# Second differences of convolution taps on TensorE, and a new order of the opening, in a two-layer graph kernel

## The diff under test

VectorE still makes the first differences. The second differences and the sums are made by TensorE: it adds up in PSUM the product of the identity with one tap and of the negative identity (`neg`, made by VectorE) with another, in fp32, up to four blocks of 128 columns in a bank. ScalarE copies a bank to `w_hi`, VectorE subtracts to `w_lo`, and the bank is free again. Two blocks of first differences go through PSUM in the same way. GpSimd splits one group of plain taps. The opening of every engine has a new order; in `own_conv` the loops over `p` and `z` change places.

```diff
-        own_z = stretch_b[:].rearrange("p (z f k o) -> p z f k o", z=2, f=2, o=P)
-        sum_z = sb("sum_z", [P, S0 + S1, P])
+        neg = sb("neg", [P, P])
...
+            def own_weights(k, out):
+                first = i = 4 * k
+                while i < first + 4:
+                    (z, f), t = divmod(i // A0, 2), i % A0
+                    count = min(A0 - t, first + 4 - i)
+                    c = out[:, (i - first) * P:(i - first + count) * P].rearrange("p (k o) -> p k o", o=P)
+                    pe.matmul(c, ident[:], own_f[:, f, 1 + 2 * t:2 * (t + count):2, :], start=True, stop=False)
+                    last = pe.matmul(c, neg[:], own_f[:, f, 2 * (z + t):2 * (z + t + count) - 1:2, :], start=False, stop=True)
+                    i += count
+                last.then_inc(own_turned, 1)
+
+            def own_rest(f, out):
+                pe.matmul(out.rearrange("p (k o) -> p k o", o=P), ident[:], own_f[:, f, 2:2 + 2 * AT:2, :],
+                          start=True, stop=True).then_inc(rest_turned, 1)
+
+            def sum_weights(k, out):
...
+                    pe.matmul(c, ident[:], taps[:, 2 + 4 * t:4 * (t + count) - 1:4, :], start=True, stop=False)
+                    a = 4 * (t + half)
+                    last = pe.matmul(c, neg[:], taps[:, a:a + 4 * count - 3:4, :], start=False, stop=True)
...
             pe.wait_ge(ident_ready, 1)
-            keep_busy(12)
-            aggregate(0, 0)
+            keep_busy(28, bank[7])
+            aggregate(0, 0, graphs=(0,))
+            keep_busy(3, bank[6])
+            aggregate(0, 0, graphs=(1,))
+            keep_busy(6, bank[6])
             pe.wait_ge(small_loaded, 16)
             project(0, ps_out, uT_early)
-            keep_busy(3)
             aggregate(1, 1, ps_u1, graphs=(0,))
-            keep_busy(3)
+            pe.wait_ge(own_f_ready, 2)
+            pe.wait_ge(neg_ready, 1)
+            own_weights(3, bank[7])
             aggregate(1, 1, ps_u1, graphs=(1,))
+            own_weights(0, bank[2])
             project(1, ps_out1, uT_early)
+            own_weights(2, bank[5])
             transpose_h(0)
+            pe.wait_ge(x1_ready, 2)
+            own_rest(1, bank[1])
+            own_weights(1, bank[4])
+            pe.wait_ge(own_lo, 1)
+            own_weights(4, bank[2])
             pe.wait_ge(front_loaded, 16)
+            pe.wait_ge(own_lo, 3)
             message_inputs(0, 0)
-            pe.wait_ge(x1_ready, 1)
-            aggregate(2, 2)
+            pe.wait_ge(hT_lo_ready, 1)
+            transpose_h(1)
             pe.wait_ge(w1_lo_ready, 1)
             pe.wait_ge(consts_ready, 16)
+            pe.wait_ge(own_lo, 4)
             first_conv(0, 0)
-            pe.wait_ge(hT_lo_ready, 1)
-            transpose_h(1)
-            project(2)
-            keep_busy(6, ps_nmp)
+            pe.wait_ge(x1_ready, 1)
+            aggregate(2, 2, graphs=(0,))
+            pe.wait_ge(uT_ready, 2)
+            own_rest(0, bank[0])
+            aggregate(2, 2, graphs=(1,))
+            pe.wait_ge(own_lo, 5)
+            sum_weights(0, bank[2])
             pe.wait_ge(hT_lo_ready, 2)
             transpose_k(0)
+            project(2)
             pe.wait_ge(c1_hi_ready, 1)
             pe.wait_ge(c1_ready, 1)
             first_conv(1, 1)
-            keep_busy(6, ps_nmp)
             pe.wait_ge(msg_b_ready, 1)
             distances(0)
-            keep_busy(6, ps_nmp)
-            own_conv(1, 0, 20)
+            pe.wait_ge(x1_ready, 3)
+            sum_weights(1, bank[3])
+            pe.wait_ge(rest_lo, 2)
+            own_conv(1, 0, 10)
+            pe.wait_ge(kern_ready, 2)
+            message_inputs(1, 1)
+            own_conv(1, 10, 20)
             pe.wait_ge(kR_ready, 2)
             transpose_h(2)
+            pe.wait_ge(rest_lo, 3)
             messages(0)
-            pe.wait_ge(kern_ready, 2)
-            message_inputs(1, 1)
-            own_conv(1, 20, 40)
+            own_conv(1, 20, 30)
             pe.wait_ge(hT_lo_ready, 3)
             transpose_k(1)
-            own_conv(1, 40, 60)
+            pe.wait_ge(rest_lo, 4)
+            sum_weights(2, bank[3])
+            own_conv(1, 30, 40)
             pe.wait_ge(msg_b_ready, 2)
             distances(1)
+            own_conv(1, 40, 60)
...
-            copy_adj(1, 1, graphs=(0,))
-            relu_h0(0, 0, graphs=(0,))
-            copy_adj(1, 1, graphs=(1,))
-            relu_h0(0, 0, graphs=(1,))
+            copy_adj(1, 1)
+            relu_h0(0, 0)
...
+            act.wait_ge(own_turned, 1)
+            act.activation(w_hi[:, OWN + 12 * P:OWN + 16 * P], bank[7], ACT.Copy).then_inc(own_hi, 1)
             norm_x1(0, 0)
+            act.wait_ge(own_turned, 2)
+            act.activation(w_hi[:, OWN + 0 * P:OWN + 4 * P], bank[2], ACT.Copy).then_inc(own_hi, 1)
...
-            dve.tensor_tensor(sum_z[:, 0:S0, :], taps[:, 2:2 + 4 * S0 - 3:4, :], taps[:, 0:0 + 4 * S0 - 3:4, :],
-                              ALU.subtract).then_inc(sum_z_ready, 1)
-            dve.tensor_tensor(sum_z[:, S0:S0 + S1, :], taps[:, 2:2 + 4 * S1 - 3:4, :], taps[:, 4:4 + 4 * S1 - 3:4, :],
-                              ALU.subtract).then_inc(sum_z_ready, 1)
-            measure_x(2, 0)
-            residual0(0, 0, 0)
-            measure_rows(0, 0)
-            combine_rows(0)
-            combine_x(2)
...
             dve.tensor_tensor(own_f[:, 0, 1:HALF + 1, :], ...)
...
             dve.tensor_tensor(own_f[:, 1, 1:HALF + 1, :], ...)
+            residual0(0, 0, 0)
+            measure_rows(0, 0)
...
+            combine_rows(0)
+            measure_x(2, 0)
+            combine_x(2)
+            residual0(1, 1, 1, ps_out1, msg)
+            measure_rows(1, 1)
+            dve.wait_ge(own_hi, 2)
+            dve.tensor_tensor(w_lo[:, OWN + 0 * P:OWN + 4 * P], bank[2], w_hi[:, OWN + 0 * P:OWN + 4 * P].bitcast(F32),
+                              ALU.subtract).then_inc(own_lo, 1)
...
-            dve.tensor_tensor(own_z[:, 1], own_f[:, :, 1:1 + 2 * A0:2, :], own_f[:, :, 2:2 + 2 * A0 - 1:2, :],
-                              ALU.subtract).then_inc(own_z_ready[1], 1)
...
```

More of the change, by code:

```diff
@@ L201, in build_program @@
         pool_prep, dve_prep, ident_ready, consts_ready = sem("pool_prep"), sem("dve_prep"), sem("ident_ready"), sem("consts_ready")
-        taps_padded, own_f_ready, sum_z_ready = sem("taps_padded"), sem("own_f_ready"), sem("sum_z_ready")
+        taps_padded, own_f_ready = sem("taps_padded"), sem("own_f_ready")
         plain_hi, own_hi, rest_hi, vectors_ready = sem("plain_hi"), sem("own_hi"), sem("rest_hi"), sem("vectors_ready")
         w1_lo_ready, own_lo, rest_lo, gates_lo = sem("w1_lo_ready"), sem("own_lo"), sem("rest_lo"), sem("gates_lo")
-        own_z_ready, gates_hi = [sem(f"own_z{half}_ready") for half in range(2)], sem("gates_hi")
+        gates_hi, own_turned, rest_turned, neg_ready, plain_lo = sem("gates_hi"), sem("own_turned"), sem("rest_turned"), sem("neg_ready"), sem("plain_lo")
         x_loaded = [sem(f"x_loaded{q}") for q in range(2)]
@@ L386, in own_conv @@
                 for part in range(3):
-                    for p in range(2):
-                        for z in range(2):
+                    for z in range(2):
+                        for p in range(2):
                             for t in range(A0):
@@ L410, in own_conv @@
                                 k += 1
+            def own_weights(k, out):
[12 more added lines that the diff above has]
+            def sum_weights(k, out):
+                first = i = 4 * k
+                while i < min(first + 4, S0 + S1):
+                    half, t = (0, i) if i < S0 else (1, i - S0)
+                    count = min((S0, S1)[half] - t, first + 4 - i)
+                    c = out[:, (i - first) * P:(i - first + count) * P].rearrange("p (k o) -> p k o", o=P)
+                    pe.matmul(c, ident[:], taps[:, 2 + 4 * t:4 * (t + count) - 1:4, :], start=True, stop=False)
+                    a = 4 * (t + half)
+                    last = pe.matmul(c, neg[:], taps[:, a:a + 4 * count - 3:4, :], start=False, stop=True)
+                    i += count
+                last.then_inc(rest_turned, 1)
             def shared_conv(h, a, b):
@@ L545, in step @@
                     pe.wait_ge(x1_ready, h + 1)
+                    if is_first(n):
+                        pe.wait_ge(rest_lo, 5)
                     aggregate(h + 1, (d + 1) % 4)
@@ L740, in split_nmp @@
                 act.activation(nmp_hi[q][:], ps_nmp, ACT.Copy).then_inc(nmp_hi_ready, 1)
[L742 to L746, removed]
-            copy_adj(0, 0)
-            copy_adj(1, 1, graphs=(0,))
-            relu_h0(0, 0, graphs=(0,))
-            copy_adj(1, 1, graphs=(1,))
-            relu_h0(0, 0, graphs=(1,))
+            copy_adj(0, 0)
+            copy_adj(1, 1)
+            relu_h0(0, 0)
+            act.wait_ge(taps_loaded, 16)
+            act.activation(w_hi[:, SUM_T:WEND].rearrange("p (k o) -> p k o", k=AT), taps[:, 4:1 + 4 * AT:4, :],
```

(123 more changed lines are left out.)

40 lines of the change are left out of this document (8 added, 32 removed).

## What the kernel has to compute

```python
def _L0_gnn_ref(input, adj, weight, bias):
    d = adj.sum(axis=1) ** (-0.5)
    adj_norm = d[:, :, None] * adj * d[:, None, :]
    return einsum('bnm,bmo->bno', adj_norm, einsum('bnf,fo->bno', input, weight)) + bias

def _L1_gnn_ref(x, ...):
    xc = transpose(x, (0, 2, 1))
    h = relu(bn(conv1d(xc, conv1_w, 0)))            # 1 tap
    h = bn(conv1d(h, conv2_w, 8))                   # 17 taps, 128 to 128 channels
    x_conv = transpose(relu(h + xc), (0, 2, 1))
    s = x @ w_se.T + b_se
    A = exp(-(sq[:, :, None] + sq[:, None, :] - 2 * s @ s.T))
    msg = relu(x @ w_msg.T + b_msg)
    x_nmp = A @ msg
    gi, gh = concat([x_conv, x_nmp], -1) @ w_ih.T + b_ih, x @ w_hh.T + b_hh
    r, z = sigmoid(gi_r + gh_r), sigmoid(gi_z + gh_z)
    return (1 - z) * tanh(gi_n + r * gh_n) + z * x

h = relu(layernorm(x));  x = x + L0_gnn(h, adj)     # layer norm over the features
h = relu(layernorm(x));  x = x + L1_gnn(h, mask)    # pairs of graphs follow one another as one row of 1024 nodes
```

## Baseline

| | before |
|---|---|
| median of 3 runs | 380.26 us (380.15 to 380.65) |
| profiled execution, its own time | 380.06 us |
| its span | 378.2 us |
| TensorE busy | 361.5 us (96%) |
| VectorE busy | 283.2 us (75%) |
| ScalarE busy | 257.3 us (68%) |
| GpSimd busy | 167.6 us (44%) |
| TensorE in the chain that ended last | 88% |

### One profiled run, no edit

One profiled execution on the slowest core, in us unless ns is written; L12 is line 12 of the kernel. 1 busy time (PEld: TensorE's weight loads), 2 busy tenths in 40 slices (PEclk: granted clock), 3 DMA queues, 4 the chain that ended last, 5 costly groups with the idle time before them and its releaser, 6 DMA issues.

```text
span 378.2 us, 6984 instructions
## 1 busy us (share of the span) xinstructions
PE 361.5 (96%) x2301; PEld 328.7 (87%) x2301; DVE 283.2 (75%) x782; ACT 257.3 (68%) x578; POOL 167.6 (44%) x190
## 2 busy tenths in 40 slices
PE   5748999999999999999999999999999999999997
PEld 5636989899898989899898989899898989888986
DVE  5698899587795869587795869587795869366675
ACT  3678985869597776869497776869497776562342
POOL 3775778435361555435361555435361555131000
PEclk9878999999999999999999999999999999999999
DMA  8512002011030303011030303011030000000001
GB/s 285 201 64 86 0 3 84 2 60 53 0 114 0 113 0 114 1 45 67 0 111 0 111 0 111 0 56 55 2 112 2 28 3 29 2 29 2 28 2 55
DMA packets 9964, 19.16 MB, mean 51 GB/s; under 512 B 1105, under 2 KB 1617, under 8 KB 9809
## 3 DMA queue, kind: packets, MB, share of 16 engines
q1 hardware_dynamic: 9648, 18.36, 14.4%
q10 hardware_dynamic: 288, 0.47, 0.4%
HBM read 14.62 MB, written 4.19 MB: 50 GB/s over the span
## 4 chain that ended last, share of the span: by engine, by line
PE 88%; DVE 4%; ACT 3%; DMA 2%; issue 1%; POOL 1%; SPq 0%; POOLq 0%; ACTq 0%; DVEq 0%
PE psum L430 16%; PE psum L402 14%; PE psum L331 10%; PE psum L332 10%; PE psum L330 10%; PE psum L465 7%; PE psum L343 7%; PE psum L377 3%; PE psum L353 3%; PE psum L359 2%; PE psum L455 2%; PE psum L365 2%; DMA ADJ<-in_adj 1%; DMA X<-in_x 1%; PE psum L445 1%
## 5 line engine op out<-in xcount | busy, mean ns | idle before, releaser
L1297 POOL TENSOR_TENSOR c_lo<-c,c_hi 128x512 fp32r<-128x512 f32 x16 | 26.2, 1639 | 82.5 <-DVE k_node L966 82.0
L1253 POOL TENSOR_TENSOR roots<-powers,minus_half 128x8 f32<-128x8 f32 x16 | 26.8, 1678 | 41.8 <-ACT adjT L659 41.3
L343 PE MATMUL psum<-adjT,h 128*128 128x256 f32 x128 | 33.5, 408 | 3.6 <-ACT h L665 3.6
L1305 POOL TENSOR_TENSOR sums_lo<-sums,sums_hi 128x650 fp32r<-128x650 f32 x16 | 24.7, 1542 | 25.0 <-ACT sums_hi L690 25.0
L1025 DVE TENSOR_TENSOR nmp_lo<-psum,nmp_hi 128x512 fp32r<-128x512 f32 x16 | 11.0, 690 | 32.3 <-ACT nmp_hi L740 32.3
L716 ACT ACTIVATE kL<-psum 32x256 fp32r<-32x256 f32 x32 | 12.0, 375 | 28.8 <-PE psum L445 28.4
L343 PEld LDWEIGHTS psum<-adjT,h 128*128 128x128 f32 x128 | 25.2, 207 | 7.2 <-ACT adjT L659 3.8
L465 PE MATMUL psum<-kern,msg 128*128 128x256 f32 x128 | 30.3, 379 | 0.5 <-DVE kern L1016 0.5
L430 PE MATMUL psum<-sums_hi,w_lo 128*128 128x256 f32 x168 | 29.8, 288 | 0.0
L330 PE MATMUL psum<-hT_hi,w_hi 128*128 128x512 f32 (+1 forms) x65 | 29.4, 452 | 0.0
L1016 DVE TENSOR_TENSOR kern<-kern,adjT 128x512 f32<-128x512 f32 x32 | 23.5, 774 | 7.3 <-POOL shift L1270 4.1
(11 more groups left out here) (161 smaller groups left out, 1076.3 us busy)
## 6 DMA issues: line engine op xcount, KB each, us to landing
ADJ<-in_adj SPq DMA_DIRECT2D x32, 256.0 KB, 3.3
X<-in_x SPq DMA_DIRECT2D x15, 256.0 KB, 3.7
out_y<-stretch_a SPq DMA_DIRECT2D x15, 256.0 KB, 2.1
stretch_a<-in_taps SPq DMA_DIRECT2D x1, 1088.0 KB, 8.1
gates_f<-in_gates SPq DMA_DIRECT2D x1, 576.0 KB, 5.1
X<-in_x ACTq DMA_DIRECT2D x1, 256.0 KB, 2.6
out_y<-stretch_a SPq DMA_DIRECT2D x2, 128.0 KB, 1.8
small<-in_small ACTq DMA_DIRECT2D x1, 200.5 KB, 3.9
```

Of the source, the lines that this page charges most:

```text
L343: last = pe.matmul(out[:, b * N:(b + 1) * N], h0[:, b * NT + mt, :], adjT[d][:, b, mt, :], start=mt == 0, stop=mt == NT - 1)
L1253: pool.tensor_tensor(roots0[q][:], powers0[:], minus_half[:], ALU.pow).then_inc(roots0_ready, 1)
L1297: pool.tensor_tensor(c1_lo[:, :, 2 * q:2 * q + 2, 2:2 + QPH], c1[q][:, :, C1PAD:C1PAD + N].rearrange("p b (j f) -> p f b j", f=4), c1_hi[: ...
L1305: pool.tensor_tensor(sums_lo[:, :, 2 * q:2 * q + 2, 1:SROW], sums[:, :, :, 0:SROW - 1], sums_hi[:, :, 2 * q:2 * q + 2, 1:SROW].bitcast(F32 ...
```

## Timing with the edit

The kernel now needs 0.57% less time.

| | before | after |
|---|---|---|
| median | 380.26 us (378.57 to 382.48, 7 runs) | 378.14 us (377.94 to 378.65, 7 runs) |
| ratio to before | | 0.9943 (95% interval 0.9922 to 0.9965) |
| profiled execution | 380.06 us, span 378.2 us | 377.94 us, span 376.2 us |
| mean granted clock of TensorE | 0.986 | 1.00 |
| TensorE, VectorE busy | 361.5 us, 283.2 us | 369.6 us, 275.9 us |

The account below looks back on a forecast made before the run. TensorE bounds the steady work, VectorE and ScalarE the opening. Of 16 to 17 us reusable on TensorE, products take 14.3, leaving 2 to 3, less bank waits of 1 to 2: net 1.4 us, 378.9 us, between 375.8 and 382.3.

Parts of the forecast that it names:

- TensorE has room for the products: Opening, TensorE: 8448 fp32 columns of products take about 14.3 us and fit into 16 to 17 us of reusable time.
- the room left over is the gain: Opening, TensorE: 2 to 3 us left after the products, less 1 to 2 us of bank waits, give net 1.4 us.
- the wait for X: Opening, VectorE: first residual began only at 17.98 us, behind statistics that waited for the X load until 17.09.
- the half clock: Opening, TensorE from 25 to 30 us: costs about 2 us more, with about 1.5 more for the first aggregation.
- The first residual starts 2 to 3 us earlier: Opening, VectorE: with the measurement that waits for X moved behind it, the first residual can start 2 to 3 us earlier.
- The new waits for banks, 1 to 2 us: Opening, TensorE: waits for ScalarE's copies and VectorE's subtractions to free a bank take 1 to 2 us off the gain.
- Taking work from VectorE: Opening, VectorE: second differences and sums leave it, 2 x 1.48 us among them; the chain waits for VectorE and ScalarE.
- The way to the slower side: Opening: products stand before first transposes and message inputs, ScalarE frees banks late; 3 us more, about 383 us; slower 0.28.

## Looking back

### Why the prediction was right

The forecast was 378.9 us (375.8 to 382.3) and faster; measured were 378.14 us, 2.1 us less than before where 1.4 were expected.

**The main cause.** The opening of the old kernel lost time in two ways, and the change ended both. VectorE stood in front of the first residual waiting for a load of X that a later step needed, until 17.1 us. And TensorE, idle for 7.7 of the 30 us from 10 to 40, was granted half clock in stretches of them (0.50 from 25 to 30 us). With the statistics of X moved behind the residual and the gaps filled with idle matmuls, and nothing else, the old kernel came to a ratio of 0.9946 (0.9931 to 0.9962); the change has 0.9943 (0.9922 to 0.9965). In us, on different chips, that is 378.70 against 378.14, and in the profiled runs the opening ended at 57.59 us, against 58.82 before and 56.60 with the change. So the two account for more than half of the gain, and by the ratios for all of it. The move alone gave 0.9961, the fillers alone 0.9984, not clear of no change.

**TensorE has room for the products: right.** The forecast set 14.3 us of products, at 1.73 us for 1024 columns, against 16 to 17 us of idle time, fillers and half clock. In the chain of the new kernel the 5120 columns of second differences took 8.6 us, which is the forecast's price, and TensorE was busy for 28.91 of the 30 us, at full clock.

**That the room left over is the gain: not so, and the near hit of the sum is partly luck.** The forecast took the products (14.3 us) and the waits for banks (1 to 2) off the room (16 to 17) and called the rest the gain, 1.4 us. But time of TensorE that is set free here doesn't shorten the kernel: with 6.3 us of the products left out its ratio was 0.9927, 0.6 us faster, which the intervals don't tell from none, and the opening ended at 56.55 us instead of 56.60. TensorE then waited for the chains of the other engines. The forecast named the right losses, the wait for X and the half clock, but its sum doesn't say what they were worth.

**The first residual starts 2 to 3 us earlier: nearly right**, 1.9 us (15.97 instead of 17.90). What was not seen is that in the new order this is worth nothing by itself: with the wait for X put back the new kernel stayed at 0.9942, because TensorE has products to make until the tile is there. The products cover the wait, or the move removes it; one of the two is enough.

**The new waits for banks, 1 to 2 us: the term that was too large.** From 11 us to the end of the opening TensorE's gaps are 0.17, 0.21 and 0.15 us, and none ends on VectorE giving a bank back. Such a wait exists but lies behind the products: with half of them left out TensorE waited 1.16 us for a VectorE subtraction ahead of the first message inputs.

**Taking work from VectorE was given as a part of the gain: not shown.** The old kernel with VectorE's arithmetic left as it was reaches the same ratio within the intervals. What the products give besides is 0.1 us by the ratios, 0.6 us by the medians and 1.0 us by the two traces, and the runs don't settle it. On one chip the new kernel with the wait for X put back and the old one with fillers and the move took 378.54 and 378.70 us. Within the new order the arithmetic can't simply go back: with the subtractions on VectorE again it took 384.65 us, 384.93 us with the clock kept by fillers, and 381.65 us with the sums at a better place. A large part of that is not the work itself: in the last of these kernels four operations of VectorE, beside operations of GpSimd, took 3.7 us longer than at other places. So the products are one way to fill TensorE's gaps that leaves VectorE free enough for the new order. They are not what made most of the gain.

**The way to the slower side** (products in front of the first transposes) didn't come: the first transposes began at 23.57 us instead of 23.88. The first message inputs did come later, at 28.32 instead of 26.12, behind products, but the aggregation that followed them at half clock before, in 3.13 us, now takes 1.74 at full clock, and by the third pair's transposes the new kernel was ahead again, 42.88 us instead of 43.45.

Still open is how the 2.1 us divide between the clock and the wait for X. Each alone gave a part that depends on the other: with the move alone the runs were at 378.6 to 378.9 us or at 380.7 to 381.3, the slower ones at the lower clock. In the new kernel the clock was never taken away by itself.

### What to carry to other kernels

Before arithmetic is moved between engines, fill the idle engine's gaps with dummy work and take the first wait for a load out of the busy engine's way: two edits of a few lines showed here what a rewrite of the opening could be worth. Look at the spread of the runs as well as at their median, since a clock that falls and a load that is waited for show as a spread (3.9 us before; 3.5 us with the gaps filled, 0.5 us with the wait gone too). Work put on an idle engine costs little while the chains of the others end as late: leaving out 6.3 us of products gave 0.6 us or less. And look what runs on GpSimd beside the new place of a VectorE operation: two sums put on VectorE beside GpSimd's splits took 3.8 us instead of 1.5.

### What the runs showed of the hardware

VectorE's operations with all operands in SBUF took longer where a wide GpSimd operation had begun before them; those that read PSUM did not. The subtraction of 128x640 took 0.82 us where it began before GpSimd's next operation, and 2.15 us where it began 0.5 us into GpSimd's split of `c_lo`. The split of 128x512, 0.68 us at other places, took 2.00 us beside that split, and a copy of 128x48, beside the split of the sums, 1.42 us, where it took 0.19 us at its shortest. Where VectorE came first, it was GpSimd's operation that took longer; in the old kernel a VectorE split of 128x1280 kept its 1.48 us and GpSimd's split of `c_lo`, begun 0.03 us after it, took 2.85 us, where it took 1.54 and 1.55 in the new kernel:

```profile
41.89 1.48 DVE L1128 TENSOR_TENSOR w_lo<-stretch_b,w_hi 128x1280 fp32r<-128x1280 f32 x1
```

```profile
41.92 2.85 POOL L1297 TENSOR_TENSOR c_lo<-c,c_hi 128x512 fp32r<-128x512 f32 x1 [0.49 <-ACT c L706]
```

The nine subtractions of the same size out of PSUM took 0.67 to 0.69 us each in the new kernel, the one at 34.98 us beside GpSimd's `c_lo` among them:

```profile
34.98 0.69 DVE L1185 TENSOR_TENSOR w_lo<-psum,w_hi 128x512 fp32r<-128x512 f32 x1 [1.29 <-ACT w_hi L843]
```

```profile
34.55 1.55 POOL L1355 TENSOR_TENSOR c_lo<-c,c_hi 128x512 fp32r<-128x512 f32 x1
```

The Trainium skill says, in SBUF — State Buffer, section SBUF: two separate sides, that GpSimd and a VectorE operation that has two SBUF inputs, or runs in a mode that uses two ports, share a pair of ports by an exclusive lock: the one that starts first keeps it for the whole instruction, and the other waits. The traces agree: the VectorE copy of 128x48, begun 0.10 us after GpSimd's split of the sums, ended at 47.18 us, when that split had come to its end (47.14), and which of the two engines was held followed from which had begun. The copy has one input; whether it ran in a two-port mode no trace shows. That splits out of PSUM escape this is a side gain of putting the differences into PSUM. How much of the 2.1 us it is was not measured; the old kernel with fillers and the move, whose splits still read SBUF, came to a ratio of 0.9946 without it.
